# Attention and gated feed-forward on eight cores: seven banks of PSUM for the second pass's scores behind the last tile of the first pass

**Trace summary.** One profiled execution on the slowest core, in us unless ns is written; L12 is line 12 of the kernel. 1 busy time (PEld: TensorE's weight loads), 2 busy tenths in 40 slices (PEclk: granted clock), 3 DMA queues, 4 the chain that ended last, 5 costly groups with the idle time before them and its releaser, 6 DMA issues.

```text
span 97.4 us, 2985 instructions; the slowest of 8 cores (96.0 to 97.4 us)
## 1 busy us (share of the span) xinstructions
PE 90.2 (93%) x1150; PEld 50.6 (52%) x1150; DVE 67.5 (69%) x138; ACT 62.7 (64%) x128; POOL 48.8 (50%) x102
## 2 busy tenths in 40 slices
PE   4999799999999998999999999999999999999860
PEld 2668344454649883534444646466453632346540
DVE  4584894626899499999879898999999322001660
ACT  0414349567441669977979779687589898993310
POOL 7704307999999116563654354536414547442000
PEclk9999999999999999999999999999999999999997
DMA  0983001244424413224231420000000020000003
GB/s 14 229 212 110 0 0 27 54 110 96 98 68 97 111 34 82 66 57 108 58 85 36 103 66 3 7 0 3 7 0 10 0 86 25 7 0 0 0 0 108
DMA packets 7581, 5.30 MB, mean 54 GB/s; under 512 B 1552, under 2 KB 7312, under 8 KB 7568
## 3 DMA queue, kind: packets, MB, share of 16 engines
q1 hardware_dynamic: 6048, 4.13, 17.6%
q10 hardware_dynamic: 1520, 0.98, 3.8%
HBM read 1.38 MB, written 0.52 MB: 20 GB/s over the span
## 4 chain that ended last, share of the span: by engine, by line
PE 81%; ACT 10%; DVE 4%; issue 2%; POOL 1%; POOLq 0%
PE ov L816 18%; PE s L785 13%; PE s L694 10%; ACT probs L522 9%; PE s L746 8%; PE ov L824 8%; PE s L714 5%; PE s L701 5%; PE s L679 3%; PE s L685 2%; PE s L726 2%; PE s L754 2%; PE ov L701 2%; PE s L657 1%; DVE y_sb L613 1%
## 5 line engine op out<-in xcount | busy, mean ns | idle before, releaser
L571 DVE TENSOR_REDUCE rowmax<-s 128x2 f32<-128x1024 f32 (+3 forms) x64 | 44.7, 753 | 5.7 <-PE s L754 5.4
L522 ACT ACTIVATE probs<-s 128x512 f32<-128x512 f32 x80 | 41.6, 604 | 6.9 <-PE s L785 6.5
L414 POOL TENSOR_SCALAR_AFFINE_SELECT probs<-probs 128x256 f32<-128x256 f32 (+1 forms) x54 | 23.3, 445 | 23.0 <-ACT probs L522 22.8
L785 PE MATMUL s<-stack 64*64 64x384 bf16 (+3 forms) x256 | 22.6, 305 | 0.8 <-ACT probs L522 0.5
L816 PE MATMUL ov<-probs,v_cols 128*32 128x512 f32 (+3 forms) x256 | 22.2, 442 | 0.0
L746 PE MATMUL s<-stack 64*64 64x320 bf16 (+7 forms) x256 | 16.2, 291 | 0.2
L785 PEld LDWEIGHTS s<-stack 64*64 64x64 bf16 x256 | 9.0, 105 | 11.3 <-ACT probs L522 6.3
L746 PEld LDWEIGHTS s<-stack 64*64 64x64 bf16 x256 | 7.0, 105 | 9.0 <-DVE rowmax L571 4.8
L754 PE MATMUL s<-diag,ident_b 64*64 64x128 bf16 (+1 forms) x160 | 10.4, 206 | 0.0
L824 PE MATMUL ov<-ident 128*128 128x256 bf16 x46 | 8.0, 357 | 1.4 <-POOL ident L362 1.4
L816 PEld LDWEIGHTS ov<-probs,v_cols 128*32 128x32 f32 x256 | 5.8, 108 | 6.5 <-issue 5.3
(11 more groups left out here) (94 smaller groups left out, 93.4 us busy)
## 6 DMA issues: line engine op xcount, KB each, us to landing
stack<-parts SPq DMA_DIRECT2D x48, 64.0 KB, 2.0
x_nat<-in_x SPq DMA_DIRECT2D x1, 256.0 KB, 6.6
stack<-mT_sb SPq DMA_DIRECT2D x16, 4.0 KB
y<-y_sb SPq DMA_DIRECT2D x1, 256.0 KB, 2.3
wg_int<-in_wg ACTq DMA_DIRECT2D x1, 192.0 KB, 3.8
wu_int<-in_wu ACTq DMA_DIRECT2D x1, 192.0 KB, 5.6
wd_int<-in_wd ACTq DMA_DIRECT2D x1, 192.0 KB, 6.2
x_nat<-in_x SPq DMA_DIRECT2D x1, 128.0 KB, 2.6
```

The source lines that it names most:

```text
L414: nc.gpsimd.affine_select(out=part, in_=part, compare_op=ALU.is_ge, fill=0.0, base=0, pattern=[[0, part.shape[1]], [1, 128]], channel_mult ...
L522: nc.scalar.activation(probs[n % 2][:, i, :], bank[BANK["key", m]], ACT.Exp, scale=float(E) ** -0.5).then_inc(exp_done, 1)
L571: last = nc.vector.tensor_reduce(rowmax[:, n % 2, :, group], s1[m % 2][:, :, col:col + width], AXIS_X, ALU.max)
L785: last = mm(dst[G * h:G * h + G, col:col + L - 128 * j], stack[b][rows, 2 * slot + 1, 128 * j + G * h:128 * j + G * h + G], stack[b][rows, ...
```

**Old kernel.**

- time, median of 3 runs: 99.21 us (98.94 to 100.33)
- time of the profiled execution: 99.09 us
- span of the profiled core, the slowest: 97.4 us (all cores 96.0 to 97.4)
- TensorE matmuls busy: 90.2 us, 93%
- VectorE busy: 67.5 us, 69%
- ScalarE busy: 62.7 us, 64%
- GpSimd busy: 48.8 us, 50%
- chain that ended last: TensorE 81%, ScalarE 10%, VectorE 4%

**Computes.**

```python
xn = _layernorm(x, axis=-1)                     # x: (16, 512, 128) f32
q = jnp.einsum('bld,dhe->blhe', xn, Wq)         # 16 heads of 8; k and v likewise
a = jnp.einsum('bqhd,bkhd->bhqk', q, k) / Dh ** 0.5
a = jnp.where(mask, a, NEG_INF)                 # causal
a = jax.nn.softmax(a, axis=-1)
o = jnp.einsum('bhqk,bkhd->bqhd', a, v)
s = jnp.einsum('blhe,hed->bld', o, Wout)
g = _silu(down(_silu(gate(xn)) * up(xn)))       # hidden 384
x = x + s * g
```

**Change tried.** The word `wide` stands in the list behind the 60th tile of the second pass (key 59, counted from 0), four such tiles behind the last tile of the first pass. From there on a tile that takes its bank in turn takes it from seven: r0, r1, r2 (beginning with the one whose turn it is), a0, a1, b0, b1. Before, it was three to the end. The word `wo`, which no engine reads, is gone from the list. The order of all tiles stays. Tiles with a bank of their own in the list keep it.

```diff
-key key row key at at row key key key row at row key key at at mx key ev!v key wo row key row key!m key on key
-key row at row row key!m key oT at mx row key!m key row key at at key row key key at key key key out@a0 key
+key key row key at at row key key key row at row key key at at mx key ev!v key row key row key!m key on key key
+row at row row key!m key oT at mx row key!m key row key at at key row key key at key key wide key out@a0 key
 key!m at at mx key key!m key key!m at key key ev!v key at key!m key key!m at key key!m at key key!m at key!m key
 key at at at on ev at ev on@b1 on@a1 oT oT@b0 out@b1 out
...
 def make_banks():
 
-    bank_of, before, last, turn = {}, {}, {}, 0
-    for name, where in ORDER:
+
+    bank_of, before, last, turn, late_turn, wide = {}, {}, {}, 0, 0, False
+    for k, (name, where) in enumerate(ORDER):
+        if name[0] == "wide":
+            assert k > LAST_ROW
+            wide = True
         if not where:
             continue
-        if where == "r":
+        if where == "r" and wide:
+            ring = [f"r{(turn + n) % RING}" for n in range(RING)] + ["a0", "a1", "b0", "b1"]
+            where, late_turn = ring[late_turn % len(ring)], late_turn + 1
+        elif where == "r":
             where, turn = f"r{turn % RING}", turn + 1
         bank_of[name] = where
```

**Effect.** Change in run time: -1.3%.

| | before | after |
|---|---|---|
| time, median | 99.58 us (98.94 to 100.5, 6 runs) | 98.07 us (97.69 to 98.48, 6 runs) |
| ratio to before | | 0.9871, 95% interval 0.9832 to 0.9909 |
| span of the slowest core (core 6 before, core 1 after) | 97.4 us | 96.0 us |
| TensorE matmuls busy, on that core | 90.2 us | 88.5 us |

A forecast was written before the change was run, and what follows sets the result against it. The prediction took TensorE to be nearly full from the end of the first pass, ScalarE close behind. Of at most 0.37 us idle time it counted about 0.25: 99.21 - 0.25 is 98.95 us, range 98.3 to 99.6.

The forecast's parts named there:

- The direction: Whole kernel: forecast faster, 98.95 us, by taking away the wait for the exponent three tiles back; within 2% at chance 0.95.
- what can come back is its idle time ... at most 0.37 us: Second pass, 75 to 90 us: only TensorE's idle time, 0.29 and 0.08 us, was claimed recoverable.
- The 2.07 us of exponents in the chain of waits: At 78.91 us, the one place where the chain leaves TensorE; TensorE was said to work through most of it.
- Tiles moved forward past that stretch come back as work that is waiting anyway: Behind the 2.07 us of exponents: order on each engine stays; last attends, normalisation and store keep their length.
- The way to the other side: Last quarter's scores: TensorE arrives before the maxima's stores land, mx stands behind VectorE, time 99.6 us; no own chance given.
- The shared bank: Bank a0, where mx follows the out tile: VectorE finishes reading at 77.89, before mx at 78.32, 0.43 us left.
- A part of the idle time belongs to ... reading ov: In TensorE's idle time, out tile and reading ov take a part, so about 0.25 of 0.37 us was counted.

**Why the prediction was wrong in its size.**

The figures are of the stretch from the start of the last `mx` matmul to the start of VectorE's last add. It is 16.32 us before and 15.18 us after, within 0.01 us on all eight cores, and its 1.14 us are nearly all of the 1.28 us that the kernel gained.

The main cause of the 1.14 us: with three banks a score tile cannot start before the exponent three tiles back is done, and four score tiles stood still for it, 1.20 us in all. At those waits TensorE issues score tiles one at a time, at ScalarE's pace. Two tiles that could have shared the array run one behind the other, and no banks are filled ahead for the time that TensorE spends in an attend (the word `at`), so ScalarE runs dry in its turn (0.6 us idle in front of its 18 exponents before, none after). Given seven banks but the waits of three, the stretch went to 16.41 us; with the waits gone it is 15.18 us. With four banks ScalarE's idle time is gone too and the stretch is 15.34 us. How the 1.14 us divides between TensorE's matmuls and ScalarE's idle time, no run shows.

- **The direction was right.** Less waiting for banks, no work removed: 98.07 us, a ratio of 0.9871. The forecast was 98.95 us (99.21 - 0.25 is 98.96), with 98.3 as its lowest: 0.25 us were counted where the stretch gave 1.14.
- **The step that failed was the bound: "what can come back is its idle time ... at most 0.37 us".** It took busy time for work. Four matmuls of a single score tile take 0.41 us and eight of two tiles 0.43 us, so two tiles split by a wait are counted as nearly twice the busy time for the same work. In the stretch busy time fell by 1.43 us (14.99 to 13.56 us for the same 175 matmuls) and idle time rose by 0.29 us. The Trainium skill, "TensorE: Matmul & The Clock Gate" (Part 3), says that matmuls at different tile positions overlap, at about 4 ns more for each; four more matmuls cost 0.02 us here, which agrees.
- **The 2.07 us of exponents in the chain of waits were the sign, and were explained away.** They were read as idle time only where TensorE's record had a gap. The pauses of the weight loads say more: score tiles' loads paused for exponents eight times before and four times after. The four that stayed have the same lengths in both kernels, and each stands behind an attend that was still running. The four that are gone make 1.20 us, beside a gain of 1.14.
- **"Tiles moved forward past that stretch come back as work that is waiting anyway" was half true.** With seven banks for the first half of the tail alone (up to the first attend of the seventh quarter) 0.53 us are gained; with seven for the second half alone, 0.62 us. The prediction looked for most of its gain in the first half: the second, where TensorE seemed full (4.92 and 5.00 of 5 us busy), gave over half.
- **The way to the other side did not appear as told.** It said that TensorE, further ahead, would come to the last quarter's score tiles before the stores of the row maxima have landed, and the time end at 99.6 us. The first of these tiles starts 0.99 us behind the attend ahead of it before and 1.00 us after, so no wait for a store is seen there. What was lost of the lead was lost one attend later, to a wait of 0.35 us for a mask: TensorE is 0.88 us ahead of the kernel before at the first attend of the seventh quarter, 0.47 us at the next, and 1.17 us at the first attend of the last quarter.
- **The shared bank was judged rightly.** VectorE has read the out tile 0.43 us before `mx` starts in its bank, after as before.
- **"A part of the idle time belongs to ... reading ov" was not borne out.** With three banks and one attend moved ahead of one score tile, the copy of `ov` started 0.64 us earlier (1.65 us behind `mx` in place of 2.29), and the next attend started when it had before, at 3.05 us. With seven banks the copy does cost: that attend waits 0.26 us for it.

**What to carry to other kernels.**

Where one engine fills buffers in bursts and another empties them at an even pace, ask how far the first can run ahead, not whether it looks idle. A matmul that waits between two others that could have shared the array makes TensorE look busier, so read the pauses of its weight loads and compare a burst with the same matmuls back to back elsewhere in the trace. A pause of a weight load that lasts only while the engine's own earlier matmuls run is no wait for a buffer, even where the profile names another engine. One bank more than three brought 0.98 of the 1.14 us here; a first buffer beyond the tight number is the one to look for.

**What was not expected of the hardware.**

Two score tiles on the two halves of the array's rows cost 0.43 us together against 0.41 us for one alone, so the busy time of one set of 175 matmuls in the same order lay anywhere from 13.56 to 14.99 us, by the waits between them alone. And the time of the tail is very steady while the time of the whole is not: the stretch from the last `mx` to the last add is the same within 0.01 us on eight cores, while the start of that `mx` differs by up to 1.4 us between them.
